# A masked recurrence with wide products in place of four narrow ones

### What is the reference?

```python
def _mlp(params, z):
    W0, W1, P0, P1 = params
    h = z @ W0 + z @ P0
    h = jax.nn.silu(h)
    return h @ W1 + h @ P1
def step(carry, xs):
    cp, cm = carry
    k_t, v_t, q_t, a_t, th_t, e_t = xs
    g = jax.vmap(jax.grad(loss_fn))(cp, k_t, v_t)        # loss: mean((_mlp(params, k) - v) ** 2)
    nm = jax.tree_util.tree_map(lambda m, gg: m * s(e_t) - s(th_t) * gg, cm, g)
    np_ = jax.tree_util.tree_map(lambda p, m: p * (1.0 - s(a_t)) + m, cp, nm)
    out_t = jax.vmap(_mlp, in_axes=(0, 0))(np_, q_t)
    return ((np_, nm), out_t)
```

### What does the change do?

- The newest and the late part of a gradient (`add_gradient_whole`) are one product with 128 columns of weights in place of four with 32; the middle part (`add_gradient`, 1 to 7) stays.
- The stored y rows are 128 wide, and their product is one in place of four. The product that subtracts v moves ahead of the forward products and becomes one product into psP.
- h isn't turned by a transpose of its own: ScalarE writes it beside the slopes, and one transpose turns both.
- The gradient rows of a chunk go to a ring (`Dring`) in the order of slot and sequence. At the chunk's edge two masked products of the ring add them to the first four steps of the next chunk, and two more in the steps after the edge to the other twelve. Copies on the sync queue take the ring's rows to the old store (`Drow`), from which older rows are added as before, in steps 7 to 14, those of the second half of the sequence by one product for each half of h.
- The table of the masked product is written and read through memory (`store_edges`, `load_edge`) and spread by GpSimd (`edge_weights`). The first weights are applied in steps 3 to 6 of a chunk, and not in 7 and 12 to 14.

```diff
+def store_edges(nc, e, CW, CE, c, part, stored):
+
+    R, row, slot, k = part
+    t = slice(CH * c + CH, CH * c + 2 * CH)
+    for s in range(2):
+        e.dma_start(CE[c, :, slot:slot + k, s, :].rearrange("b k t -> k b t"), CW[row:row + k, R, :, s, t]).then_inc(stored, 16)
+
+
+def copy_parts(c):
+
+    return [(b, *part) for part in product_parts(c) for b in range(B)]
...
-    FIRST = (AHEAD, 12, 13, 14)
+    FIRST = (3, 4, 5, 6)
+    EDGE = 4
+    COPY = 1
...
+                def edge_weights(c):
+
+                    e.wait_ge(raw_in, RAW_DMA * (c + 1))
+                    e.wait_ge(gathered, c + 1)
+                    e.tensor_tensor(edge_own[:, :, :, :], ap(edge, 0, [1, CH], [0, B], [CH, 2]),
+                                    own_batch[:, :].unsqueeze(1).unsqueeze(3).to_broadcast([128, CH, B, 2]), ALU.mult).then_inc(edge_set, 1)
...
+            def load_edge(e, c):
+                e.dma_start(edge[:, :, :].rearrange("p s t -> p (s t)"), CE[c].rearrange("b k s t -> (b k) (s t)")).then_inc(raw_in, 16)
...
+                    if c + 3 < NCH and 7 <= i < 7 + len(product_parts(c + 2)):
+                        store_edges(nc, e, CW, CE, c + 2, product_parts(c + 2)[i - 7], stored)
+                        n_stored += 2
...
-                    e.dma_start(bass.AP(Yrow, k * D, [[CH * D, B], [1, D]]), yrow[:, t % 2, :]).then_inc(y_in[t % 2], 16)
+                    e.dma_start(bass.AP(Yrow, k * 2 * D, [[CH * 2 * D, B], [1, 2 * D]]), yrow[:, t % 2, :]).then_inc(y_in[t % 2], 16)
...
-                        e.wait_ge(gathered, c + 2)
+                        e.wait_ge(gathered, c + 1)
+                        if c:
+                            e.wait_ge(kept_in, copied(c))
                     for j in QUAD:
-                        e.dma_start(Drow[t % TL:t % TL + 1, t // TL, j % 2:B:2, HALF * (j // 2):HALF * (j // 2) + HALF], drow[32 * j:32 * j + 4, t % 2, :]).then_inc(d_in[t % 2], 16)
+                        e.dma_start(bass.AP(Dring[q], (CH * (j % 2) + k) * HID + HALF * (j // 2), [[2 * CH * HID, 4], [1, HALF]]), drow[32 * j:32 * j + 4, t % 2, :]).then_inc(d_in[t % 2], 16)
+                    if 0 < c < NCH - 1 and COPY <= i < AHEAD - 1:
+                        if i == COPY:
+                            landed(e, d_in, D_DMA, CH * c + CH - 1 - CH)
+                        parts = copy_parts(c - 1)
+                        n = -(-len(parts) // (AHEAD - 1 - COPY))
+                        for b, R, row, slot, rows in parts[n * (i - COPY):n * (i - COPY) + n]:
+                            e.dma_start(Drow[row:row + rows, R, b, :], Dring[(c - 1) % 2][CH * b + slot:CH * b + slot + rows, :]).then_inc(kept_in, 16)
...
+                        e.activation(ap(hsp, HROW, [1, 2], [2, B]), streams(x)[:, :, :, 0], ACT.Silu).then_inc(h_spread, 1)
...
+                def edge_terms(c, hf, lo, hi):
+
+                    return e.matmul(outputs(c + 1)[:, lo:hi, hf, :], Dring[c % 2][:, HALF * hf:HALF * hf + HALF],
+                                    edge_own[:, lo:hi, :, :].rearrange("p t b s -> p t (b s)"), start=False, stop=True, skip_group_check=True)
+
+                def block_whole(c, R, b):
+
+                    for hf in range(2):
+                        e.matmul(outputs(c)[:, :, hf, 2 * b:2 * b + 2], Drow[:, R, b, HALF * hf:HALF * hf + HALF],
+                                 CW[:, R, b, :, CH * c:CH * c + CH].rearrange("p s t -> p t s"), start=False, stop=True, skip_group_check=True)
+
+                def minus_v(t):
+
+                    c, i = divmod(t, CH)
+                    if i == 0:
+                        e.wait_ge(v_in[c % 2], V_DMA * (c // 2 + 1))
+                    e.matmul(psP[low(0, 12), :], v_at[:, :], vrow[c % 2][:, D * i:D * i + 2 * D], start=True, stop=False)
+
+                def add_gradient_whole(t, lo, hi):
+
+                    q, k = place(t)
+                    return e.matmul(bank[q][:, 32 * (k + lo):32 * (k + hi)], drow[:, t % 2, :],
+                                    Cm[q][:, SLOTS[k] + lo:SLOTS[k] + hi, :].rearrange("p t s -> p (t s)"), start=False, stop=True, skip_group_check=True)
...
+                    minus_v(t)
                     e.wait_ge(h_ready, t + 1)
...
-                                              start=(hf == 0 and u == 0), stop=(hf == 1 and u == 1))
+                                              start=(g > 0 and hf == 0 and u == 0), stop=(hf == 1 and u == 1))
...
-                        e.transpose(psH, ap(hdiag, 0, [HSTEP, 2 * B]), ident[:, :]).then_inc(h_turned, 1)
+                        e.wait_ge(h_spread, t + 1)
                         e.wait_ge(sloped, t + 1)
                         e.transpose(psSp, hsp[:, :], ident[:, :]).then_inc(turned, 1)
...
-                    if i == 0:
-                        e.wait_ge(v_in[c % 2], V_DMA * (c // 2 + 1))
-                    for g in QUAD:
-                        e.matmul(psY[grp(g), :], vrow[c % 2][:, D * i:D * i + D][:, part(g)], sel_v[:, :], start=True, stop=False)
                     landed(e, y_in, Y_DMA, t)
-                    for g in QUAD:
-                        e.matmul(psY[grp(g), :], Yrow[:, part(g)], scm[:, :], start=False, stop=False)
+                    e.matmul(psY, Yrow[:, :], scm[:, :], start=True, stop=False)
...
-                        add_gradient(t - 1, LATER, last)
-                    old = (CH * c - 1) // TL if c else 0
+                        add_gradient_whole(t - 1, LATER, last)
+                    old = range(-(-(CH * c - 1) // TL)) if c and c + 1 < NCH else ()
                     if ends:
+                        e.wait_ge(edge_set, c + 1)
                         landed(e, d_in, D_DMA, t)
-                        for R in range(old, (t + TL - 1) // TL):
-                            for b in range(B):
-                                mm = block_terms(c + 1, R, b)
-                        mm.then_inc(gathered, 1)
+                        for hf in range(2):
+                            edge_terms(c, hf, 0, EDGE)
+                    if c and i in (1, 2):
+                        mm = edge_terms(c - 1, i - 1, EDGE, CH)
+                        if i == 2:
+                            mm.then_inc(gathered, 1)
+                    if i == AHEAD and old:
+                        e.wait_ge(kept_in, copied(c))
+                    if AHEAD <= i < AHEAD + B and len(old) > 1:
+                        block_whole(c + 1, 1, i - AHEAD)
 
                     e.wait_ge(d_ready, t + 1)
                     if t + 1 < CH:
                         e.wait_ge(c_first, k + 1)
                     else:
                         e.wait_ge(c_ready, CH * ((t + 1) // CH - 1) + k + 1)
-                    add_gradient(t, 0, 1).then_inc(x_ready, 1)
+                    add_gradient_whole(t, 0, 1).then_inc(x_ready, 1)
                     if j == 0:
                         make_terms(n, 0, 6)
                     if j == 1:
                         if i in FIRST:
                             f = FIRST.index(i)
                             first_weights(c + 1, f // 2, CH // 2 * (f % 2), CH // 2 * (f % 2 + 1))
-                        if i == AHEAD:
-                            landed(e, d_in, D_DMA, old * TL)
                         if AHEAD <= i < AHEAD + B and old:
-                            for R in range(old):
-                                block_terms(c + 1, R, i - AHEAD)
+                            block_terms(c + 1, 0, i - AHEAD)
```

More of the change, by code:

```diff
@@ L1237, in store_weights, with table_layer @@
     ins.then_inc(stored, 16)
-def table_layer(nc, KQ, GT, CW, Wth, UE, zP, AD, AC, CD, WD, GD, ahead):
+def table_layer(nc, KQ, GT, CW, Wth, UE, zP, AD, AC, CD, CE, WD, GD, ahead):
     with ExitStack() as ctx:
@@ L1308, in _ @@
                     e.dma_start(CD[NCH - 1, :, s, used_slots:, :].rearrange("b k t -> b (k t)"), zero[:, 0:(CH - used_slots) * CH]).then_inc(stored, 16)
-                n += 3
+                e.dma_start(CE[0, :, 0:1, :, :].rearrange("b k s t -> b (k s t)"), zero[:, 0:2 * CH]).then_inc(stored, 16)
+                n += 4
                 for c in (0, NB - 1):
@@ L1379, in _ @@
                     store_products(nc, e, CW, CD, 1, part, ahead)
+                for c in range(2):
+                    for part in product_parts(c):
+                        store_edges(nc, e, CW, CE, c, part, ahead)
                 e.wait_ge(weighed, 2 * len(pairs))
@@ L1457, in ap, with recurrent_layer @@
     return bass.AP(t, off, [[row, t.shape[0]]] + [list(q) for q in dims])
-def recurrent_layer(nc, CW, Wth, UE, zP, AD, AC, CD, WD, VD, HB, W0, P0, W1, P1, ahead):
+def recurrent_layer(nc, CW, Wth, UE, zP, AD, AC, CD, CE, WD, VD, HB, W0, P0, W1, P1, ahead):
     STEPS = L + 1
@@ L1473, in recurrent_layer @@
     HSTEP = 6
+    HROW = 8
     YSTEP = 5
@@ L1486, in recurrent_layer @@
         own_batch, sel_st, sel_row = sb("own_batch", [128, B]), sb("sel_st", [128, 2 * B]), sb("sel_row", [128, 2 * B])
-        sel_v = sb("sel_v", [128, 2 * B])
```

(59 more changed lines are left out.)

5 lines of the change are left out of this document (2 added, 3 removed).

### Where does the old version spend its time?

How to read it: one execution, slowest core, us unless ns; L and a number is a source line. 1 busy time by engine, 2 the same in 40 slices (tenths; PEclk the granted TensorE clock), 3 DMA queues, 4 the chain that set the end, 5 groups by cost and what they waited for, 6 DMA issues and landing times. The chain is left out here.

```text
span 1806.4 us, 98069 instructions; the slowest of 8 cores (1786.7 to 1806.4 us)
## 1 busy us (share of the span) xinstructions
PE 1530.2 (85%) x43269; PEld 984.0 (54%) x43269; DVE 666.0 (37%) x2411; ACT 488.2 (27%) x2122; POOL 488.0 (27%) x955
## 2 busy tenths in 40 slices
PE   5888546288989899998988898989899999998898
PEld 2555314155566566665655555656566565665632
DVE  7445567323333233332332323323233233332243
ACT  3234324122222222222222222222222222222154
POOL 0000211452423333424324142332332424320010
PEclk9789655599999999999999999999999999999789
DMA  1000001300000000000000000000000000000100
GB/s 32 1 1 2 5 2 52 55 10 9 9 10 8 10 8 10 9 10 8 10 8 10 8 10 9 9 10 8 10 8 10 9 10 8 9 8 8 25 1 12
DMA packets 50940, 20.34 MB, mean 11 GB/s; under 512 B 36742, under 2 KB 49110, under 8 KB 50518
## 3 DMA queue, kind: packets, MB, share of 16 engines
q1 hardware_dynamic: 49062, 13.51, 3.9%
q10 hardware_dynamic: 1456, 0.56, 0.2%
HBM read 7.98 MB, written 1.48 MB: 5 GB/s over the span
## 5 line engine op out<-in xcount | busy, mean ns | idle before, releaser
L1978 PE MATMUL rec_bank<-rec_state,rec_h_diag 128*4 128x128 f32 x7968 | 300.2, 273 | 50.3 <-ACT rec_h_diag L1779 45.3
L2025 PE MATMUL rec_bank<-rec_state_turned,rec_y_diag 128*4 128x128 f32 x7936 | 282.8, 272 | 15.4 <-DVE rec_y_diag L1880 10.7
L1946 PE MATMUL rec_bank<-rec_c_own,rec_d_row 128*32 128x32 f32 (+8 forms) x4984 | 227.5, 266 | 23.1 <-DVE rec_d_row L1892 18.7
L1650 POOL COPY rec_h_cols<-rec_h_diag 128x16 f32<-128x16 f32 x248 | 52.4, 211 | 651.3 <-PE rec_bank L1988 651.3
L1978 PEld LDWEIGHTS rec_bank<-rec_state,rec_h_diag 128*4 128x4 f32 x7968 | 169.7, 86 | 92.1 <-ACT rec_h_diag L1779 70.5
L2025 PEld LDWEIGHTS rec_bank<-rec_state_turned,rec_y_diag 128*4 128x4 f32 x7936 | 168.2, 85 | 89.7 <-DVE rec_y_diag L1880 81.3
L1768 ACT ACTIVATE rec_h_row<-rec_bank 16x128 f32<-16x128 f32 x248 | 66.3, 267 | 430.1 <-PE rec_bank L1995 377.8
L1604 POOL TENSOR_TENSOR rec_c_own<-rec_c_raw,rec_sel_row 128x512 f32<-128x512 f32 (+3 forms) x240 | 174.1, 733 | 0.0
L1946 PEld LDWEIGHTS rec_bank<-rec_c_own,rec_d_row 128*32 128x32 f32 x4984 | 108.8, 110 | 80.1 <-DVE rec_d_row L1892 37.2
L1768 ACT ACTIVATE rec_y_row<-rec_bank 8x64 f32<-8x64 f32 x248 | 52.9, 213 | 364.7 <-PE rec_bank L2042 364.7
L1863 DVE SCALAR_TENSOR_TENSOR rec_om<-rec_h_diag,rec_tg 128x16 f32<-128x16 f32 x248 | 44.7, 180 | 229.8 <-ACT rec_tg L1781 229.8
(11 more groups left out here) (385 smaller groups left out, 2566.8 us busy)
## 6 DMA issues: line engine op xcount, KB each, us to landing
rec_d_rows<-rec_d_row SPq DMA_DIRECT2D x992, 2.0 KB
rec_y_rows<-rec_y_row SPq DMA_DIRECT2D x248, 2.0 KB
rec_h_rows<-rec_h_row SPq DMA_DIRECT2D x248, 8.0 KB
tab_gates_all<-between_gates_by_batch SPq DMA_DIRECT2D x8, 248.0 KB
tok_xin<-in_x_dram SPq DMA_DIRECT2D x2, 512.0 KB, 5.0
rec_ab_col<-between_ab SPq DMA_DIRECT2D x2, 512.0 KB
moe_wr<-in_L_ffn_W_dram SPq DMA_DIRECT2D x2, 512.0 KB
rec_c_raw<-between_c_windows SPq DMA_DIRECT2D x60, 8.0 KB
```

Source lines behind the costliest of these rows:

```text
L1650: e.tensor_copy(ap(Hcol, k, [B * CH, 2], [CH, B]), by_key).then_inc(h_kept, 1)
L1946: mm = e.matmul(bank[q][grp(j), 32 * (k + lo):32 * (k + hi)], drow[:, t % 2, 32 * j:32 * j + 32], Cm[q][:, SLOTS[k] + lo:SLOTS[k] + hi, :] ...
L1978: mm = e.matmul(psP[low(g, 4), :], hdiag[:, own:own + 4], SM[now][:, hf, 2 * g + u, :], start=(hf == 0 and u == 0), stop=(hf == 1 and u == 1))
L2025: e.matmul(psB[low(2 * hf + v, 4), :], ydiag[:, v, 4 * u:4 * u + 4], SMT[now][:, 2 * u + v, hf, :], start=(u == 0), stop=False)
```

### How long did it take before?

| what | value |
|---|---|
| median of 3 runs | 1809.36 us (1804.54 to 1811.19) |
| profiled execution, its own time | 1808.18 us |
| its span, slowest core (7) | 1806.4 us |
| span of the other cores | 1786.7 to 1803.3 us |
| mean granted TensorE clock, core 7 | 0.932; 0.9 or more in each slice of the recurrence |
| TensorE busy, matmul | 1530.2 us (85%), 43269 instructions |
| TensorE busy, weight load | 984.0 us (54%) |
| VectorE, ScalarE, GpSimd busy | 666.0, 488.2, 488.0 us |
| one plain step (y_diag of one step to that of the next) | 4.80 us |

### Faster or slower?

Slower: a run takes 0.98% more time than it did.

The kernel after takes 1828.91 us (median of 4 runs, 1819.76 to 1832.79) against 1808.46 us before. The ratio of the two is 1.0098, with an interval of 1.0053 to 1.0142: slower, by 18 us as the ratio has it and by 20 us as the medians have it.

A forecast was written before the change was run, and what follows sets the result against it. Bound: the chain of 248 recurrence steps, 4.80 us each, across TensorE, ScalarE and VectorE. Terms: 32 + 20 + 14 + 8 + 8 - 30 = +52 us; with some products fitting gaps, likeliest 1840 us, range 1792 to 1875.

The forecast's parts named there:

- The edge: At a chunk edge, 128 masked-product records taking 2.59 us become two wide products of about 0.6; fifteen edges save 30 us.
- fewer records give nothing: The v and y-history products stand in the shadow of the pred_rows product, so fewer records ahead of it gain nothing.
- v ahead of the forward products: The v product doesn't fit where first weights or renewal terms already stand: some 110 steps x 0.2 = 20 us added.
- The sync queue makes the y row late: Copies in four to five steps of a chunk, 0.62 us per issue, bring the queue past the step's length: 8 us added.
- The newest gradient as one wide product: On the chain, two full-width loads in turn make it 0.4 to 0.45 us against 0.27: 248 x 0.13 = 32 us added.
- Whole products of older rows: Whole products of the second half of the rows add 56 steps x 0.25 = 14 us on the chain.
- Edge terms after the edge: Edge terms in the two steps after a chunk edge add 8 us on the chain.
- the likeliest case: Whole kernel: 1840 us, below the full sum since some added products may fit into gaps better than charged.

### Why the prediction had the right direction, and which terms were mis-sized

The kernel became slower, 1828.9 us, where 1840 us was forecast within 1792 to 1875, with slower as the likeliest outcome. A leg below is the time from the start of one operation of a step's chain to the start of the next (h_diag, pred_rows, y_diag, sc_back, d_row), summed over the steps as the mean of the eight cores.

The main cause of the outcome: the chunk edge gained 47 us, and the fourteen steps between two edges lost 80 us. Of these, 29 us are y rows that come late from the sync queue. 24 us stand in the leg from h_diag to pred_rows, where the v product now stands ahead of the forward products, since one wide y product leaves it no room in the wait for pred_rows. 27 us stand in the leg from d_row to h_diag, where the newest gradient is one wide product and other wide products stand ahead of it. Smaller gains of 8 us in the other two legs come off.

Two of these costs were removed, each alone. With v and y history put back as four narrow products each, the kernel took 1808.4 us against 1806.1 us before, a ratio of 1.0016 in place of 1.0098. With the copies on the sync queue left out, so that the older rows enter as zeros, it took 1812.1 us against 1807.8 us before, 1.0021. Either is worth about 15 us by these ratios and 22 and 19 us in the recurrence, most of the measured loss. They don't simply add up: with v, y history and the newest gradient all narrow, about 1791 us was expected from the single costs, and 1814.5 us was measured. Both removed together was not run.

Step by step:

- **The edge, forecast -30 us; too small.** The wide masked products took 0.46 us where 128 records had taken 2.59 us, and the last steps of the 15 chunks became 27.5 us shorter together. The forecast missed that the step behind the edge was slow too: these became 19.2 us shorter. Why is not shown. TensorE's gaps marked "issue", in which it waits for nothing that the profile shows, are largely gone, 30.5 us before and 4.0 after outside the y product; no run tested that by itself.
- **v and y history: "fewer records give nothing"; right for what it said, and half of the matter.** Both stood in the wait for pred_rows before, and the y product still does. But one product with 128 columns of weights loads them in two records that took 0.30 us, where four narrow products' eight loads took 0.16 us in the trace of the kernel before: the narrow loads start 0.007 us apart, the wide ones 0.11 or more. With v alone put back into that wait, the leg from pred_rows to y_diag became 0.28 us longer in the median step, and the kernel took 1855.5 us; with y history narrow too, it took 1808.4 us. The Trainium skill, "TensorE: Matmul & The Clock Gate", section "LDWEIGHTS (loading the stationary operand)", says that a load's time goes with the columns, P / 1.2 ns: by that an estimate of 107 ns for each of the two. The trace agrees in the distance of the two starts, 110 ns (the older rows' and the newest gradient's two loads, median), and in the slope, but not in the length of a record: that was 85 ns with 4 columns, 110 with 32 and 192 with 128 (144 for the single load of a turning). That four narrow loads cost less than one wide one fits "TensorEngine Tiling (Array Packing)" of the Trainium skill, section "Key Properties", by which different tiles can load and multiply in parallel.
- **v ahead of the forward products, forecast +20 us; right in the cause, and near in size.** Putting v and y back narrow took 24.7 us off the leg from h_diag to pred_rows, 13.8 of them in the four steps after the first weights of each chunk (0.23 us a step) and the rest spread over the others.
- **The sync queue makes the y row late, forecast +8 us; this step failed in its size by three to four times.** The leg from pred_rows to y_diag grew by 29.0 us in the fourteen steps between the edges. Leaving out the copies took 16.2 us off it. Another part is the second step of a chunk, 12.9 us: six loads hold the queue for 2.3 us ahead of the y row. Five of them stood there before, 0.41 us are new; that the slow edge used to hide them is likely, but not tested. With the y row issued first, that leg fell by 13.2 us, but the h row came late and the leg from sc_back to d_row grew by 13.9 us. The forecast weighed the copies against a step's length and left out the loads.
- **The newest gradient as one wide product, forecast 248 x 0.13 = +32 us; right in the plain step, too large in all.** The product took 0.41 us instead of 0.27, and the leg from d_row to h_diag 0.11 us more. Put back narrow, that leg lost its 0.11 us again where no wide product stands right ahead of the newest gradient, 12.8 us in 124 steps. Behind another wide product the narrow one starts later, 0.14 us after d_row in place of 0.05 behind the whole products of older rows, and in the rest of the sequence 2.3 us were lost. So the leg gave back only 10.5 us in all. The time can't tell this: 1824.5 us at a ratio of 1.0112, with an interval of 1.0033 to 1.0191, against 1.0098 of the kernel after. With v and y narrow as well, the narrow gradient took 1814.5 us and the wide one 1808.4 us; the other legs grew by 13.7 us there, for which no cause is shown.
- **Whole products of older rows, forecast +14 us; about 3 us beside the wide gradient.** They stand in steps 7 to 14 of the later seven chunks. In steps 9 to 13 the leg from d_row to h_diag grew by the same 0.11 us as elsewhere; steps 7 and 8 show 0.3 and step 14 0.19. With the newest gradient put back narrow these steps were still 8.1 us longer than before. So this term and the last overlap, and the sum counted them both in full.
- **Edge terms after the edge, forecast +8 us:** 6.4 us on the leg from d_row to h_diag, with the newest gradient's share in it.

What the late gradient as one product and the shared turning of h are worth was not tested; the legs from y_diag to sc_back and from sc_back to d_row fell by 4.2 and 7.9 us.

The terms summed to +52 us, and the likeliest case was set at +31; the measured difference is +20. The newest gradient and the whole products were charged too high and the edge's gain too low, which together outweighed the queue's missing 21 us. The direction came from the mechanism; that the time fell so near owes something to errors of opposite sign.

### What carries over to other kernels?

Count the width of the weights and not the records. Four 32-column products side by side loaded in 0.16 us where one with 128 columns took 0.30; here wide products paid clearly only at the edge, where two replaced 128 records on the chain. Before moving work into a wait, measure how much of the wait is left: here 0.04 us decided where another product had to go. Before narrowing one product, look at the one ahead of it. And where a queue's issues already fill a step, an added DMA makes a row late that the chain needs; here putting another row first only changed which one.

### What did the runs show of the hardware that was not expected?

- How long an issue holds the sync queue did not grow with the bytes in these rows: a y row held it for 0.61 us with 2.0 KB before and for 0.59 with 4.0 KB after (medians), an h row with 8.0 KB for 0.60, a copy with mostly 16 KB for 0.57. Table loads held it for 0.32 to 0.40. From the issue of an h row to the start of the product that waited for it, 1.9 us passed. The Trainium skill, "DMA: Bandwidth & Descriptors", section "Anatomy of one DMA — SWDGE (gpsimd) path", gives a fixed cost of about 2.0 us for a DMA, fitted there for another way of issuing; the one wait seen here agrees.
- A narrow product behind a wide one starts later than a wide one does. Behind the whole product of older rows, in steps 9 to 13 of the later chunks, the newest gradient started 0.14 us after d_row ended with 32 columns and 0.05 with 128. Behind the edge terms it was 0.53 and 0.44 us in the second step of a chunk, 0.48 and 0.39 in the third.
- TensorE's "issue" gaps outside the y product, in the mean of the eight cores, were 4.0 us with 36885 instructions (the kernel after), 5.2 with 38373 (newest gradient narrow), 9.4 with 39873 (v and y narrow), 18.4 with 41361 (all three narrow) and 30.5 with 43269 (before). But the count alone doesn't set them: with v alone narrow they were 0.5 us with 38379, and with the y row issued ahead of the loads 18.4 with 36885, 15.4 of these ahead of the product that waits for the h row. No run tested what makes them.
